# Scan stage of a hybrid block: accumulations, one drive and ScalarE's copies in another order, and a sixth state by scaled copies

## The chip, the cores and the metric

One core of a Trainium2 chip runs the kernel. Its engines work side by side and meet at semaphores: TensorE (PE, with PEld for its weight loads), VectorE (DVE), ScalarE (ACT), GpSimd (POOL) and SyncE (SP, which here only starts DMAs). Each engine carries out its own list of instructions in order. The metric is the device time of one execution in microseconds; the kernel before took 2151.79 us (median of three runs, 2151.43 to 2154.67).

## The reference, cut to what matters

The block is attention, a mixture of experts, two layers of a selective state space model ("mamba") and a mixture of experts again, on 4 x 1024 tokens of 128 channels. The change touches the mamba part alone:

```python
def _selective_scan(u, dt, A, Bm, Cm, Dvec):
    dA = jnp.exp(dt[..., None] * A)
    dBu = dt[..., None] * Bm[:, :, None, :] * u[..., None]
    def step(h, xs):
        dA_t, dBu_t, C_t = xs
        h = dA_t * h + dBu_t
        y = jnp.einsum('bdn,bn->bd', h, C_t)
        return (h, y)
    ...
    return jnp.swapaxes(ys, 0, 1) + u * Dvec
```

There are 256 inner channels (two halves of 128) and 16 states a channel. In each layer a short convolution, a silu, a projection to the rows B, C and dt and a softplus come ahead of this scan, and a gate (z) and an output projection behind it.

## The kernel before, in words

The scan stage is the function `mamba()`. It works on 16 units: a unit is one layer of two, one of two streams and one stretch of 512 tokens. Units 0, 1, 2, 4, 6, 8, 10 and 12 are of the first layer, the others of the second. Units that continue a stretch before them (2, 4, 7, 9, 10, 12, 14, 15) start from a kept column, and their scans take some 0.06 us longer; behind step 6 of units 4, 6, 8, 10, 12, 14 and 15 DVE adds the second layer's output of the unit before (L2341, L168). A unit has 16 steps, one for each state n, so a step is G = 16 U + n. What one step needs:

- the decay exp(dt A): ACT writes it for both halves (`decays`, L2087), several steps ahead, into a ring of eight;
- the drive dt u B, which is made in one of three ways. For nine of the 16 states PE spreads the row B over the partitions into a PSUM bank (`rows_b`, L1840, two matmuls), and DVE multiplies it there by dt u (`drive`, L2308, two instructions). For the states in `ACROSS` (five: 2, 5, 8, 11, 14) ACT multiplies the turned dt u by a column of B (`scale`, L2107, four instructions of 128x256), and PE turns the product back into the bank (`upright`, L1865, eight transposes). For the states in `AWAY` (4 and 12) POOL multiplies dt u by rows of B that a DMA has spread (`drive`, L2261); there the decay, not the drive, goes into the PSUM bank, and ACT writes it only when the bank's last reader is done;
- the scan itself: DVE, two instructions (L2328), one for each half;
- the product with C: POOL, one instruction (L2274, `seen`);
- the sum over states: PE adds the turned product into the two banks Y (`accumulate`, L1882, eight transposes). When state 15 is in, ACT copies Y away (`turn_y`, L2114), PE turns it back (`turn_back`, L1904) and DVE multiplies it by the gate (`gate_y`, L2333, behind the scan of state 4 of the next unit); then PE projects it out (L1912, L1916).

In the same steps the next unit V = U + 1 is got ready: PE's convolution (`convolve`, L1798), ACT's copies of it (`convolved`, L2018), silu with its two table loads (L2024, L2025), PE's rows of B, C and dt (`rows_of`, L1811), ACT's copy and rounding of them (`round_high`, L2048 and L2050, then `round_middle` L2054 and `round_low` L2058), PE's steps of dt (`steps_of`, L1822), ACT's two readings of each (`steps_in`, L2062 and L2063), the softplus (`soft`, L2067 and L2069), POOL's two instructions for dt and dt u (L2282, L2285), PE's turn of dt u (L1857) and ACT's copy of it (L2098). `skipped` (L2042) is u times D, `keep` (L2135) carries a last column to the next stretch.

The order is written out by hand: every engine has one loop over the steps, and tables of numbers say behind which step an instruction stands. `DECAYED[n]` lists the states whose decays stand in step n, `ADDED[n]` the accumulations, `ACROSS_AT` and `AWAY_AT` the step at which a state's copy or drive is made, `Y_COPY`, `SILU`, `DT`, `SOFT` and others the step of one instruction. At step G, PE first fills the bank of state G + 1 for half 0 (`refill(G + 1, 0)`), then accumulates, then fills half 1, then does the rest. The bank of state G + 1 is free when the scan of state G - 1 is done. POOL's product of step G waits for the accumulation of G - 4, DVE's scan of step G for POOL's product of G - 4.

Of the kernel before, what the change touches and what calls it, by code (L numbers as in the profile page):

```python
# [59 lines left out]
NL, DI, NS, TAPS, RANK = 2, 256, 16, 4, 8  # L60
# [19 lines left out]
def hybrid_block_kernel(nc, a, out):  # L80
    ctx = ExitStack()
    with ctx:
# [171 lines left out]
        def ahead_up(pe, made, c, k):  # L254

            at = GU_AT + (k * (NC - 1) + c) * P
            pe.matmul(made.bank(c, k), experts[:, at:at + P], made.cols, start=True, stop=True).then_inc((made.s_first, made.s_up)[k], 1)
# [1364 lines left out]
        def mamba():  # L1622
# [4 lines left out]
            with scope:  # L1627
# [7 lines left out]
                HIST = TAPS - 1  # L1635
                RING, B_RING, SEEN, C_GROUP, C_RING, SCALED = 4, 2, 4, 2, 4, 2
                AWAY = (4, 12)
                AWAY_AT = {15: 4, 6: 12}
                ACROSS = (2, 5, 8, 11, 14)
                ACROSS_AT = {15: 2, 1: 5, 3: 8, 6: 11, 9: 14}  # L1640
                TILES = SEG // P
                DT_ROWS = RANK + 1
                GROUPS = NS // C_GROUP
# [54 lines left out]
                N_UNITS = len(UNITS)  # L1698
                STEPS = N_UNITS * NS
# [11 lines left out]

                CONVOLVED = {15: (0, (0, 1)), 0: (0, (2, 3)), 2: (1, (0, 1, 2)), 3: (1, (3,))}
                GATED = (11, 12)
                Y_COPY, BACK, SILU, OUT, ROWS, DT, SOFT, SKIP, DELTA, DELTA_U, GATE, B_TURN, TURN, DU_TURN, SKIPPED = 2, 4, 4, 5, 6, (7, 8), 9, 11, 9, 11, (9, 12), 12, 13, 14, 8
                DECAYED = [[2, 3], [5], [6], [4], [], [7, 8], [9], [10], [11], [], [13], [12], [14], [15], [NS], [NS + 1]]
                ADDED = [[-2], [-1], [], [0], [1], [2], [3], [4], [5], [6], [7], [8], [9], [10], [11, 12], [13]]

                uses0 = [("turn", 1), ("gate", 0), ("b", 0), ("du", 0)]
                uses1 = [("gate", 0), ("du", 0)]
                for U in range(N_UNITS):  # L1720
                    V = U + 1
# [26 lines left out]
                with nc.Block() as block:  # L1748
# [23 lines left out]
                    def _(pe):  # L1772
# [101 lines left out]
                        def accumulate(G):  # L1874
                            U, n = divmod(G, NS)
                            pe.wait_ge(s_seen, G + 1)
                            if n == 0:
                                wait(pe, s_turned, U)
                            for i in range(TILES):
                                for h in range(HALF):  # L1880
                                    at = i % 2 * DI + h * P
                                    mm = pe.matmul(Y[:, i // 2, at:at + P], seen[:, n % SEEN, h, i * P:(i + 1) * P], ident[:], is_transpose=True,  # L1882
                                                   start=(n == 0 and at == 0), stop=(n == NS - 1), skip_group_check=True)
                            mm.then_inc(s_acc, 1)
# [58 lines left out]
                        for G in range(STEPS):  # L1943
                            U, n = divmod(G, NS)
                            V, W = U + 1, U - 1
                            added = [m for m in ADDED[n] if m >= 0 or U]
                            refill(G + 1, 0)
                            for m in added[0:1]:
                                accumulate(U * NS + m)
                            refill(G + 1, 1)  # L1950
                            if V < N_UNITS:
                                if n in CONVOLVED and n < NS - 1:
# [22 lines left out]
                                turn_delta_u(V)  # L1975
                            if n == SKIP:
                                add_skip(U)
                            for m in added[1:]:
                                accumulate(U * NS + m)
                            if n == GATE[0] and V < N_UNITS:  # L1980
                                gate(V, 0)
                            if n == NS - 1 and U + 2 < N_UNITS:
# [8 lines left out]
                        pe.wait_ge(s_state, (STEPS - 1) * HALF)  # L1991
                        for k in range(2):
                            ahead_up(pe, made, 1, k)
                        accumulate(STEPS - 2)
                        pe.wait_ge(s_state, STEPS * HALF)
                        ahead_up(pe, made, 2, 0)
# [7 lines left out]
                    def _(act):  # L2004
# [55 lines left out]
                        def steps_in(V, h):  # L2060
                            act.wait_ge(s_side0, nth0[f"dt{h}", V] + 1)
                            act.activation(delta[:, V % 2, h, :], SIDE0, ACT.Relu)  # L2062
                            act.activation(delta_u[:, V % 2, h, :], SIDE0, ACT.Abs).then_inc(s_read0, 1)  # L2063
# [122 lines left out]
                        for G in range(STEPS):  # L2186
                            U, n = divmod(G, NS)
                            V, W = U + 1, U - 1
                            for m in DECAYED[n]:
                                if m != AWAY[0] and (m < NS or V < N_UNITS):  # L2190
                                    decays(U * NS + m)
                            if n == Y_COPY and W >= 0:
                                turn_y(W)
                            if V < N_UNITS:
                                if n == Y_COPY:
                                    convolved(V, 0)
                                if n == SILU:
                                    convolved(V, 1)
                                    silu(V)
                            elif n == SILU:  # L2200
                                silu_gate(U)
                            if n == ROWS and W >= 0:
                                projected(W)
                            if V < N_UNITS:
                                if n == ROWS:
                                    round_high(V)
                                if n == DT[0]:
                                    steps_in(V, 0)
                                    round_middle(V)
                                if n == DT[1]:  # L2210
                                    steps_in(V, 1)
                                if n == SOFT:
                                    soft(V)
                                    round_low(V)
# [261 lines left out]
```

## Time and profile before

| | us |
|---|---|
| median of three runs | 2151.79 |
| the profiled execution, its own time | 2155.13 |
| its span | 2153.4 |
| scan stage (DVE's scans), within the span | about 777 to 1592 |
| busy in the whole span: PE, DVE, ACT, POOL | 2010.9, 1497.0, 1201.7, 1441.6 |

The span is the time between the first and the last instruction of the profile; the execution's own time lies 1.7 us above it. A busy share is an average over stages with different limits: in the scan stage four engines are busy for nine tenths of the time, and what matters there is which of them the others wait for. Instructions of DVE and ACT overlap their neighbours by about a tenth of a microsecond, so a step is measured from start to start.

### The profile page before, as it was taken

The numbers are of one execution on the slowest core, as the hardware profiler recorded it, in microseconds if no ns is written. First come the engines' busy times: TensorE is split into PE (matmuls) and PEld (weight loads), VectorE is DVE, ScalarE is ACT, GpSimd is POOL, SyncE is SP. The second block draws the span as 40 slices with busy tenths as digits, with TensorE's granted clock in tenths as the row PEclk, the third lists the DMA queues.
The fourth block names the chain that finished last, engine by engine and source line by source line (L and its number), as shares of the span: only waits on it lengthen the run. The fifth ranks groups of instructions, "written<-read, shape, count | busy, mean of one in ns | idle before, by whom it ended". The sixth has DMA issues, their size and how long they took to land. (4 is left out here: it accounts for less than half of the span.)

```text
span 2153.4 us, 42455 instructions
## 1 busy us (share of the span) xinstructions
PE 2010.9 (93%) x14350; PEld 1539.6 (71%) x14351; DVE 1497.0 (70%) x2749; ACT 1201.7 (56%) x2399; POOL 1441.6 (67%) x972
## 2 busy tenths in 40 slices
PE   7998999999999979889998888898879999999998
PEld 5886448999999536556665555565554489999994
DVE  6887684333333579999999999999976833333335
ACT  5775423222222279998998888889834232222222
POOL 6774005767767259999999998999950067777670
PEclk9999999999999999999989999999899999999999
DMA  8000100000001423332232222322224000000014
GB/s 304 1 0 8 33 1 21 24 24 26 26 24 24 111 97 101 94 104 91 100 96 93 93 96 90 99 91 100 90 103 179 1 22 26 24 26 26 24 24 121
DMA packets 72198, 141.91 MB, mean 66 GB/s; under 512 B 9835, under 2 KB 43629, under 8 KB 69910
## 3 DMA queue, kind: packets, MB, share of 16 engines
q1 hardware_dynamic: 62998, 121.86, 17.4%
q0 software_dynamic: 9088, 18.63, 3.2%
q8 instruction: 61, 1.00, 0.2%
q14 instruction: 51, 0.42, 0.1%
HBM read 123.81 MB, written 16.65 MB: 65 GB/s over the span
## 5 line engine op out<-in xcount | busy, mean ns | idle before, releaser
L2274 POOL TENSOR_TENSOR m_seen<-m_state,experts 128x1024 f32<-128x1024 f32 x256 | 601.2, 2369 | 63.7 <-DVE m_state L2328 56.2
L2328 DVE TENSOR_TENSOR_SCAN m_state<-experts,ps 128x512 f32<-128x512 f32 x448 | 540.2, 1235 | 1.5 <-PE ps L1865 1.3
L1882 PE MATMUL ps<-ident,m_seen 128*128 128x128 f32 x2048 | 283.1, 284 | 35.7 <-POOL m_seen L2274 35.7
L1882 PEld LDWEIGHTS ps<-ident,m_seen 128*128 128x128 f32 x2048 | 247.2, 147 | 74.2 <-POOL m_seen L2274 52.6
L2087 ACT ACTIVATE experts<-delta,experts 128x512 f32<-128x512 f32 x448 | 291.3, 713 | 1.0 <-DVE delta L2354 0.5
L1596 POOL COPY f_weights<-experts 128x1898 f32 x142 | 252.4, 1778 | 23.8 <-issue 23.4
L1419 PE MATMUL ps<-zu,f_weights 128*128 128x128 f32 x1988 | 241.4, 275 | 1.7 <-issue 1.7
L1419 PE MATMUL first_up_ps<-f_xT,f_weights 128*128 128x128 f32 x1988 | 241.4, 275 | 1.7 <-issue 1.7
L1419 PEld LDWEIGHTS first_up_ps<-f_xT,f_weights 128*128 128x128 f32 x1988 | 233.2, 192 | 2.5 <-issue 2.5
L1419 PEld LDWEIGHTS ps<-zu,f_weights 128*128 128x128 f32 x1988 | 233.2, 192 | 2.5 <-issue 2.5
L2308 DVE TENSOR_TENSOR ps<-m_delta_u,ps 128x512 f32<-128x512 f32 x286 | 193.2, 676 | 19.3 <-PE ps L1840 19.1
L1584 POOL DMA_INDIRECT f_xin<-tokens,f_take x71 | 70.8, 997 | 151.4 <-DVE f_take L1123 132.9
L1584 POOL DMA_INDIRECT zu<-tokens,f_take x71 | 70.7, 996 | 148.8 <-DVE f_take L1123 130.2
L1168 DVE TENSOR_TENSOR first_hT<-first_gated,first_up_ps 128x512 f32<-128x512 f32 x71 | 48.9, 688 | 154.9 <-ACT first_gated L1274 151.1
L1168 DVE TENSOR_TENSOR zu<-zu,ps 128x512 f32<-128x512 f32 x71 | 48.9, 688 | 154.9 <-ACT zu L1274 151.1
L1274 ACT ACTIVATE zu<-ps 128x512 f32<-128x512 f32 x71 | 42.4, 597 | 194.8 <-PE ps L1419 156.6
L1274 ACT ACTIVATE first_gated<-first_up_ps 128x512 f32<-128x512 f32 x71 | 42.4, 597 | 194.8 <-PE first_up_ps L1419 194.8
L1840 PE MATMUL ps<-m_parts,m_spread 96*128 96x512 bf16 x288 | 115.3, 405 | 35.1 <-DVE m_state L2328 34.0
L1475 PE MATMUL f_y_ps<-experts,first_hT 128*128 x1136 | 138.5, 275 | 0.5 <-DVE f_yout L1183 0.5
L1475 PE MATMUL ps<-experts,zu 128*128 x1136 | 138.5, 275 | 0.5 <-DVE delta L1183 0.5
L2107 ACT ACTIVATE experts<-experts 128x256 f32<-128x256 f32 x320 | 136.0, 500 | 2.7 <-PE ps L1865 2.2
L1475 PEld LDWEIGHTS ps<-experts,zu 128*128 128x128 f32 x1136 | 132.4, 192 | 0.7 <-issue 0.7
(451 smaller groups left out, 3903.3 us busy)
## 6 DMA issues: line engine op xcount, KB each, us to landing
experts<-m_rows SPq DMA_DIRECT2D x144, 512.0 KB, 3.7
experts<-in_experts SPq DMA_DIRECT2D x17, 1461.0 KB, 19.2
tokens<-f_rows SPq DMA_DIRECT2D x8, 512.0 KB, 4.8
f_rows<-expert_out SPq DMA_DIRECT2D x8, 512.0 KB, 7.1
f_cols<-expert_out SPq DMA_DIRECT2D x8, 512.0 KB, 7.0
out<-X SPq DMA_DIRECT2D x4, 512.0 KB, 3.2
X<-in_x SPq DMA_DIRECT2D x4, 448.0 KB, 5.7
f_xin<-tokens,f_take POOLq DMA_INDIRECT x71
```

Of the source, the lines that this page charges most:

```text
L1168: dve.tensor_tensor(hT[:, s, A], gated[:, A], UP_A, ALU.mult).then_inc(s_hA, 1)
L1419: mm = pe.matmul(up_ps[:, bank + k, col:col + P], weights[:, s, at:at + P], xT[:, s, :], start=True, stop=True)
L1475: mm = pe.matmul(y_ps[:, 0:D], hT[:, 1 - s, c * P:(c + 1) * P], rhs, start=(c == 0), stop=(c == NC - 1))
L1584: pool.indirect_dma_start(xin[:, s, :], None, tokens_out[n], bass.IndirectOffsetOnAxis(ap=take[:, s:s + 1].bitcast(U32), axis=0)).then_inc ...
L1596: pool.tensor_copy(weights[:, s, :], experts[:, ds(where, GU)]).then_inc(s_weights, 1)
L1840: pe.matmul(PB[n % B_RING][:, h, :], spread[:, n * P:(n + 1) * P], parts[:, U % 2, :], start=True, stop=True).then_inc(s_b, 1)
L1882: mm = pe.matmul(Y[:, i // 2, at:at + P], seen[:, n % SEEN, h, i * P:(i + 1) * P], ident[:], is_transpose=True, start=(n == 0 and at == 0) ...
L2087: act.activation(PB[n % B_RING][:, h, :] if n in AWAY else dA[:, n % DECAYS, h, :], delta[:, U % 2, h, :], ACT.Exp, scale=decay[:, lhn:lhn ...
L2107: ins = act.activation(scaled[:, k % SCALED, i, :], across[:, i, :], ACT.Copy, scale=b_across[:, i * NS + n:i * NS + n + 1])
L2274: pool.tensor_tensor(seen[:, n % SEEN], state[:, n % RING], c_rep[:, Q % C_RING, n % C_GROUP, :].unsqueeze(1).to_broadcast([P, HALF, SEG]) ...
L2308: dve.tensor_tensor(PB[n % B_RING][:, h, :], delta_u[:, U % 2, h, :], PB[n % B_RING][:, h, :], ALU.mult).then_inc(s_drive, 1)
L2328: dve.tensor_tensor_scan(state[:, n % RING, h, :], decay_, drive_, before_, ALU.mult, ALU.add).then_inc(s_state, 1)
```

## The change

Six parts:

1. `ACROSS` holds six states (2, 5, 7, 9, 11, 14) in place of five (2, 5, 8, 11, 14). States 7 and 9 are now made by scaled copies on ACT and transposes on PE, state 8 by PE's spread and DVE's product: in each unit two DVE products and two matmuls go, four copies on ACT and eight transposes on PE come. `ACROSS_AT` places the copies in steps 15, 1, 3, 6, 8 and 10.
2. PE accumulates state G - 3 at every step G, between the two refills. Before, states 0 to 11 were added three steps behind, state 12 with state 11 in step 14, and states 13, 14 and 15 two steps behind.
3. ACT's copy of Y moves from step 2 to step 3; the copy of the next unit's convolution (half 0) stays in step 2 and so stands ahead of it.
4. The decays of state 7 move from step 5 to step 4, ahead of the silu, those of the next unit's state 1 from step 15 to step 14.
5. `steps_in` stands ahead of the decays of its step (10 and 11).
6. POOL's drive of state 12 moves from behind step 6 to behind step 4.

```diff
-                AWAY_AT = {15: 4, 6: 12}
-                ACROSS = (2, 5, 8, 11, 14)
-                ACROSS_AT = {15: 2, 1: 5, 3: 8, 6: 11, 9: 14}
+                AWAY_AT = {15: 4, 4: 12}
+                ACROSS = (2, 5, 7, 9, 11, 14)
+                ACROSS_AT = {15: 2, 1: 5, 3: 7, 6: 9, 8: 11, 10: 14}
...
-                Y_COPY, BACK, SILU, OUT, ROWS, DT, SOFT, SKIP, DELTA, DELTA_U, GATE, B_TURN, TURN, DU_TURN, SKIPPED = 2, 4, 4, 5, 6, (7, 8), 9, 11, 9, 11, (9, 12), 12, 13, 14, 8
-                DECAYED = [[2, 3], [5], [6], [4], [], [7, 8], [9], [10], [11], [], [13], [12], [14], [15], [NS], [NS + 1]]
-                ADDED = [[-2], [-1], [], [0], [1], [2], [3], [4], [5], [6], [7], [8], [9], [10], [11, 12], [13]]
+                FIRST_HALF = 2
+                Y_COPY, BACK, SILU, OUT, ROWS, DT, SOFT, SKIP, DELTA, DELTA_U, GATE, B_TURN, TURN, DU_TURN, SKIPPED = 3, 4, 4, 5, 6, (7, 8), 9, 11, 9, 11, (9, 12), 12, 13, 14, 8
+                DECAYED = [[2, 3], [5], [6], [4], [7], [8], [9], [10], [11], [], [13], [12], [14], [15], [NS, NS + 1], []]
+                ADDED_BEHIND = 3
...
-                            added = [m for m in ADDED[n] if m >= 0 or U]
                             refill(G + 1, 0)
-                            for m in added[0:1]:
-                                accumulate(U * NS + m)
+                            if G >= ADDED_BEHIND:
+                                accumulate(G - ADDED_BEHIND)
                             refill(G + 1, 1)
...
-                            for m in added[1:]:
-                                accumulate(U * NS + m)
...
+                        accumulate(STEPS - 3)
                         accumulate(STEPS - 2)
...
+                            if V < N_UNITS and n in DT:
+                                steps_in(V, n - DT[0])
                             for m in DECAYED[n]:
                                 if m != AWAY[0] and (m < NS or V < N_UNITS):
                                     decays(U * NS + m)
                             if n == Y_COPY and W >= 0:
                                 turn_y(W)
                             if V < N_UNITS:
-                                if n == Y_COPY:
+                                if n == FIRST_HALF:
                                     convolved(V, 0)
...
                                 if n == DT[0]:
-                                    steps_in(V, 0)
                                     round_middle(V)
-                                if n == DT[1]:
-                                    steps_in(V, 1)
```

What stands in a row on ACT between the second `steps_in` of a unit and the decays of state 12, which go into PSUM (`ps`), before (L2107 is the scaled copy, L2087 the decay, L2042 `skipped`, L2067 and L2069 the softplus):

```order
L2063 ACTIVATE m_delta_u<-ps 128x512
L2042 ACTIVATE experts<-zu,experts 128x512 x2
L2067 ACTIVATE m_delta_u<-m_delta_u 128x1024
L2069 ACTIVATE m_delta_u<-m_delta_u 128x1024
L2058 ACTIVATE m_parts<-ps 32x512
L2107 ACTIVATE experts<-experts 128x256 x4
L2087 ACTIVATE experts<-delta,experts 128x512 x2
L2087 ACTIVATE ps<-delta,experts 128x512 x2
```

and with the change, where the line numbers of this part are lower by one (L2106 is the scaled copy, L2086 the decay):

```order
L2062 ACTIVATE m_delta_u<-ps 128x512
L2086 ACTIVATE experts<-delta,experts 128x512 x2
L2041 ACTIVATE experts<-zu,experts 128x512 x2
L2106 ACTIVATE experts<-experts 128x256 x4
L2066 ACTIVATE m_delta_u<-m_delta_u 128x1024
L2068 ACTIVATE m_delta_u<-m_delta_u 128x1024
L2057 ACTIVATE m_parts<-ps 32x512
L2086 ACTIVATE experts<-delta,experts 128x512 x2
L2106 ACTIVATE experts<-experts 128x256 x4
L2086 ACTIVATE ps<-delta,experts 128x512 x2
```

One more decay (of state 11) and one more scaled copy (of state 11) now stand between `steps_in` and the decays of state 12.

What stands in a row on PE around the end of a unit, from the turn of dt u in step 14 to the first convolution of the next unit in step 0 (L1882 is the accumulation, L1840 the spread of B, L1798 the convolution), before:

```order
L1857 MATMUL ps<-ident,m_delta_u 128x128 x8
L1882 MATMUL ps<-ident,m_seen 128x128 x8
L1840 MATMUL ps<-m_parts,m_spread 128x512
L1882 MATMUL ps<-ident,m_seen 128x128 x8
L1840 MATMUL ps<-m_parts,m_spread 128x512
L1798 MATMUL ps<-experts 128x512 x2
```

and with the change, where the line numbers of this part are higher by one:

```order
L1858 MATMUL ps<-ident,m_delta_u 128x128 x8
L1841 MATMUL ps<-m_parts,m_spread 128x512
L1883 MATMUL ps<-ident,m_seen 128x128 x8
L1841 MATMUL ps<-m_parts,m_spread 128x512
L1799 MATMUL ps<-experts 128x512 x2
L1841 MATMUL ps<-m_parts,m_spread 128x512
L1883 MATMUL ps<-ident,m_seen 128x128 x8
L1841 MATMUL ps<-m_parts,m_spread 128x512
```

The accumulation that followed the turn of dt u before any refill (state 12, in step 14) is now the one between the two refills of step 15, and state 13 moves to step 0.

## Rows read from the trace of the kernel before

**Rows 1.** The windows view, units 11 to 12: length, busy PE, PEld, DVE, ACT, POOL, PEclk

```profile
1351.40:1402.50 51.10, 44.65 (x252) 29.42 (x251) 48.34 (x52) 45.55 (x84) 46.96 (x21) 0.97 0.31 95
...
1386.00:1390.00 4.00, 4.00 (x14) 2.15 (x13) 2.30 (x3) 4.00 (x10) 4.00 (x3) 0.71 0.31 110
```

**Rows 2.** The timeline of DVE, units 11 and 12: start, us, line, operation, tiles, idle before

```profile
1349.17 2.31 DVE L2328 TENSOR_TENSOR_SCAN m_state<-ps,experts 128x512 f32<-128x512 f32 x2
...
1352.51 1.21 DVE L2328 TENSOR_TENSOR_SCAN m_state<-experts,ps 128x512 f32<-128x512 f32 x1
...
1354.22 1.21 DVE L2328 TENSOR_TENSOR_SCAN m_state<-experts,ps 128x512 f32<-128x512 f32 x1
...
1373.56 1.22 DVE L2328 TENSOR_TENSOR_SCAN m_state<-ps,experts 128x512 f32<-128x512 f32 x1 [0.61 <-ACT ps L2087]
...
1386.87 0.70 DVE L2308 TENSOR_TENSOR ps<-m_delta_u,ps 128x512 f32<-128x512 f32 x1 [1.32 <-PE ps L1840]
...
1389.58 0.70 DVE L2308 TENSOR_TENSOR ps<-m_delta_u,ps 128x512 f32<-128x512 f32 x1 [0.83 <-PE ps L1840]
...
1400.20 2.43 DVE L2328 TENSOR_TENSOR_SCAN m_state<-ps,experts 128x512 f32<-128x512 f32 x2
```

**Rows 3.** The waits of DVE, then ACT, 795 to 1605: total us, times, longest

```profile
DVE ps L2308 <- PE ps L1840: 14.5, 19, 1.6
...
DVE m_state L2328 <- ACT ps L2087: 4.9, 7, 1.4
...
ACT experts L2114 <- PE ps L1882: 22.3, 14, 2.6
...
ACT zu L2018 <- PE ps L1798: 12.9, 14, 1.1
```

**Rows 4.** The timeline of ACT, unit 11

```profile
1348.41 0.69 ACT L2018 ACTIVATE zu<-ps,experts 128x512 f32<-128x512 f32 x1 [0.83 <-PE ps L1798]
...
1357.96 0.58 ACT L2048 ACTIVATE experts<-ps 40x512 f32<-40x512 f32 x1
...
1358.91 1.69 ACT L2107 ACTIVATE experts<-experts 128x256 f32<-128x256 f32 x4
...
1363.52 1.34 ACT L2087 ACTIVATE experts<-delta,experts 128x512 f32<-128x512 f32 x2
...
1372.76 1.28 ACT L2087 ACTIVATE ps<-delta,experts 128x512 f32<-128x512 f32 x2
```

**Rows 5.** The timeline of ACT, units 7 (two rows) and 12 (two rows)

```profile
1152.95 0.59 ACT L2048 ACTIVATE experts<-ps 40x512 f32<-40x512 f32 x1 [0.28 <-PE ps L1811]
...
1167.46 1.29 ACT L2087 ACTIVATE ps<-delta,experts 128x512 f32<-128x512 f32 x2
...
1416.62 0.60 ACT L2062 ACTIVATE delta<-ps 128x512 f32<-128x512 f32 x1 [0.78 <-PE ps L1822]
...
1424.44 1.29 ACT L2087 ACTIVATE ps<-delta,experts 128x512 f32<-128x512 f32 x2
```

**Rows 6.** The timeline of DVE, state 12 of units 7 and 12

```profile
1168.78 1.27 DVE L2328 TENSOR_TENSOR_SCAN m_state<-ps,experts 128x512 f32<-128x512 f32 x1
...
1426.36 1.26 DVE L2328 TENSOR_TENSOR_SCAN m_state<-ps,experts 128x512 f32<-128x512 f32 x1
```

**Rows 7.** The timeline of PE, units 11 and 12

```profile
1354.47 0.38 PE L1840 MATMUL ps<-m_parts,m_spread 96*128 96x512 bf16 x1
...
1355.87 1.91 PE L1811 MATMUL ps<-zu,x_w 128*40 128x512 f32 x4
...
1366.84 0.60 PE L1865 MATMUL ps<-ident,experts 128*128 128x128 f32 x4
...
1386.56 2.76 PE L1798 MATMUL ps<-m_hT,experts 128*128 128x512 f32 x4
...
1438.79 1.88 PE L1798 MATMUL ps<-m_hT,experts 128*128 128x512 f32 x4
```

**Rows 8.** The timeline of POOL, unit 11, step 5

```profile
1355.51 2.37 POOL L2274 TENSOR_TENSOR m_seen<-m_state,experts 128x1024 f32<-128x1024 f32 x1 [1.29 <-DVE m_state L2328]
```

## The prediction

> **What bounds the kernel now.** I read the windows by unit first, then DVE's timeline with its idle times, then the waits, then the other engines at the places that DVE waits for. The windows show a stage without a single bound: between two gates of Y, 51.1 us, DVE is busy 48.3, POOL 47.0, ACT 45.6 and PE 44.7 [rows 1]. So it is not the busy shares that decide, but who is late where. DVE's timeline gives that. I cut a unit into two halves by two scans that can be found easily, since their decay stands in PSUM: half A from the scan of state 4 to that of state 12, half B from there to state 4 of the next unit. In unit 11 half A takes 1373.56 - 1349.17 = 24.4 us and half B 1400.20 - 1373.56 = 26.6 us [rows 2]. In half A DVE waits for ACT alone, at its end: 0.61 us for the decays of state 12. In half B it waits twice for a bank that PE has to fill, 1.32 and 0.83 us, at the turn of the unit. Over the stage these are the two sorts of stall that count: 14.5 us in 19 waits for PE's spread of B and 4.9 us in seven waits for ACT's decays [rows 3].
>
> What ACT does in half A is one chain. It starts with the copy of the convolution at 1348.41, then come the silu, the rows of B, C and dt at 1357.96, and everything up to the decays of state 12 at 1372.76, with no wait in between in unit 11 [rows 4]. In half B ACT has slack: it waits 22.3 us in all for Y to be complete and 12.9 us for the convolution [rows 3].
>
> **The change, part by part.** *The sixth copied state on DVE.* Two products fewer a unit. Two scans with a product between them start 1.71 us apart, while two scans in a row last 2.31 us together [rows 2]; a product so costs 1.71 - 1.16 = 0.55 at least and 0.70 (its own row) at most. I take 0.6, so 1.2 us a unit and 19 us over 16 units. States 7 and 9 lose their product and state 8 gets one, so all of it falls into half A.
>
> *The same on ACT.* Four copies more a unit. Such a group lasts 1.69 us, 1.6 from start to start [rows 4]. Before, two groups stand between the copy of B's rows (step 6) and state 12, for states 11 and 14; now three, for 9, 11 and 14. So 1.6 us more stand in the chain that DVE waits for, in the half in which DVE gets faster by 1.2.
>
> *The same on PE.* For state 7 the spread of B, a row of 0.38, gives way to a turn of 0.60, twice, ahead of the rows of B, C and dt [rows 7]: 0.45 us later. In unit 11 those end at 1355.87 + 1.91 = 1357.78, and ACT takes them up at 1357.96, so they are 0.2 ahead; now ACT starts at 1358.2.
>
> *Decays of state 7 one step earlier.* 1.2 us of ACT (a row of 1.34 for both halves, overlap taken off [rows 4]) leave the stretch between the silu and the rows. Hidden twice over: it lies beside ACT's wait for the convolution, 0.83 us in unit 11 [rows 4], and what it frees behind the silu is spent waiting for the rows of PE. I cost it at nothing; without its cover it is 1.2 us of ACT later or earlier.
>
> *`steps_in` ahead of decays.* PE gets its bank back 1.2 us earlier, but where ACT waits for PE's second step of dt (0.78 in unit 12 [rows 5]) the decays of state 11 no longer fill the time ahead of that wait; they stand behind it, 1.2 us closer to state 12.
>
> *State 12 in half A, by kinds of units.* In units such as 11 (1, 3, 5, 11, 13) the chain from the rows to state 12 is 1372.76 - 1357.96 = 14.8 us and gets 1.6 longer: 1358.2 + 16.4 = 1374.6, and the scan follows 0.8 later as today, at 1375.4 instead of 1373.56: **1.85 us longer** each, 9.3 in all. Unit 0, without the rows' wait, has the 1.6 alone. In units such as 7 (2, 7, 8, 9) ACT starts the rows as PE ends them, so 0.45 later, at 1153.4; 14.5 + 1.6 after that are 1169.5, the scan at 1170.3 instead of 1168.78 [rows 5, 6]: 1.5 longer, 6.0 in all. In units such as 12 (4, 6, 10, 12, 14), which wait for the second step of dt, ACT starts from 1416.62, less 1.2 for DVE's products, plus 0.45 for the turn of state 9: 1415.9; 7.8 up to state 12 before, now 7.8 + 1.6 + 1.2 = 10.6: 1426.5, the scan at 1427.3 instead of 1426.36 [rows 5, 6]: 0.9 longer, 4.5 in all. Unit 15 prepares no unit and gains its 1.2. Together half A is **20.2 us longer**: the saved products come back as waits for state 12, with more on top.
>
> *Accumulations three steps behind throughout.* In half B PE stood at the accumulations of states 12 and 13 until POOL had made their products, and the next bank came late. One step later these products are there; PE no longer stands in front of them. All 19 waits, **14.5 us**, go. What would be late next is POOL's product of state 15, which now has a step more, too.
>
> *Y's copy in step 3.* The accumulation of the next unit's state 0 in the same step now waits for it, and the convolution's last tap is queued behind that. State 15 is accumulated a step later, but ACT has waited 22.3 / 14 = 1.6 us for it each time [rows 3] with the convolution's copy behind; that copy now goes first. Cost nothing; without cover, the copy of 1 us a unit.
>
> *POOL's drive of state 12 in step 4.* POOL stands idle 1.29 us ahead of step 5 and lasts 2.37 us a product [rows 8]; the drive, as long, now fills that gap and the one ahead of step 6. No cost and no gain on the path; if that cover were gone, the products of steps 5 and 6 would come 2.4 us later, and PE adds them three steps behind. SP's next load of spread rows waits for this drive and can only start earlier.
>
> **The sum** is -14.5 + 20.2 = +5.7 us. The profiled execution's own time is 2155.1, so 2160.8 for such an execution; the median of the runs shown is 3.3 lower, and so is the forecast: **2157 us**. The ends of the two unknowns: half A can be as low as -18 (ACT never late, 15 units at 1.2) and as high as +34 (1.6 + 0.45 + 0.2 for an order that waits, in all of 15), half B from -14.5 to 0: 2119 to 2186.
>
> A rule of the Trainium skill speaks for the change and against my reading (Perfetto Trace Analysis, Optimizing Scalar/DVE Operations): if DVE is saturated, moving work to the scalar engine may make sense. By that rule the sum would be the first rival's, below. DVE's 48.3 of 51.1 us [rows 1] agree with its condition; the rule does not ask where in the unit the scalar engine has the time.
>
> **The rivals.** *ScalarE takes the sixth state without loss* (not slower). ACT is idle 5 us of the 51 [rows 1], its longest idle time, ahead of Y's copy, is gone, and it may arrive at state 12 as early as today. Then half A stays as long as it is, half B gives 14.5: **2137 us**, and up to 18 less with the products. Against it: seven units have DVE waiting for ACT already today [rows 3], and the chain has no idle time to shorten. It decides at 0.6 us a unit: if ACT reaches state 12 earlier than I say by more than that, the forecast turns.
>
> *PE at its lower clock* (slower by more). In unit 11 PE's stands at the turn of the unit were followed by a stretch with a granted clock of 0.71 [rows 1], part of it at 1.2 in place of 2.4 GHz: four convolution matmuls took 2.76 us instead of the 1.88 of unit 12 [rows 7]. That is part of the 1.32 and 0.83. If longer waits at state 12 bring PE to the lower clock at the same place, half B keeps its stalls: 2157 + 14.5 = **2172 us**. For it: DVE will stand still longer, and PE with it; against it: PE has slack between states 12 and 15.
>
> *Nothing lands*: the freed products and the new copies cancel in each half, 2152.
>
> **How the numbers follow.** My forecast has a chance of 0.6, with a range of its own from 2150 to 2166; the first rival 0.22, the second 0.13, the last 0.05. A difference of 0.2% (4.3 us) is about what a measurement of this kernel can tell from none. Of the forecast's 0.6, 0.36 lie above that, 0.20 within, 0.04 below; the first rival gives 0.19 faster and 0.03 the same, the second 0.13 slower, the last 0.05 the same. So faster 0.23, same 0.28, slower 0.49. The range reaches from the first rival's time to the second's, 2137 to 2172, and leaves out the products' extra gain and half A's worst.
>
> **What would show it.** In the changed profile DVE's waits for PE's spread should fall from 14.5 us to under 4, and those for ACT's decays rise from 4.9 to 30 or more, 2 to 4 us ahead of state 12 in units such as 11. ACT's wait for Y should shrink or move behind the convolution's copy. I am wrong if DVE's waits at state 12 stay near 5 us, or if its waits for PE stay near 14.

## The result, and the profile after

The changed kernel takes **2159.7 us** (median of six runs, 2156.39 to 2163.16), the kernel before 2150.8 beside it (2146.41 to 2154.67): a ratio of **1.0042 [1.0027, 1.0058]**, slower by 0.4%. The forecast was 2157.

One thing about the two profiles first. The profiled execution of before took 2155.13 us, above its median; that of the change took 2158.78, about its median. So the spans differ by 3.5 us (2153.4 and 2156.9) where the medians differ by 8.9. What follows compares the two profiled executions, place by place; the five microseconds between these differences stay unassigned.

The windows view of the change, from one gate of Y to the next as in [rows 1], and two shorter stretches (length, busy PE, PEld, DVE, ACT, POOL, PEclk):

```profile
1355.90:1406.78 50.88, 45.34 (x258) 30.81 (x257) 47.08 (x51) 47.48 (x88) 46.88 (x21) 0.97 0.29 95
...
1373.60:1378.00 4.40, 4.30 (x24) 4.31 (x25) 4.17 (x4) 4.32 (x8) 2.18 (x2) 0.61 0.72 202
...
1388.90:1392.90 4.00, 3.86 (x17) 2.20 (x18) 4.00 (x6) 4.00 (x9) 3.95 (x3) 1.00 0.42 128
```

and the first convolution at the turn of the unit, from PE's timeline:

```profile
1389.09 1.88 PE L1799 MATMUL ps<-m_hT,experts 128*128 128x512 f32 x4
```

DVE is busy for 1.3 us less than in [rows 1], ACT for 1.9 more, and ACT is now the busier of the two. At the turn of the unit PE has its full clock (1.00, before 0.71), and the first convolution there takes 1.88 us instead of 2.76. A stretch at a lower clock now stands at 1373.6, a place where PE had its full clock before; more on that below.

The waits of DVE, ACT, PE and POOL in the changed kernel, 795 to 1605 (total us, times, longest), to hold against [rows 3]:

```profile
DVE m_state L2326 <- ACT ps L2086: 27.5, 15, 2.9
DVE m_state L2326 <- POOL m_seen L2272: 12.0, 6, 2.0
...
DVE m_state L2326 <- PE ps L1866: 3.5, 5, 1.1
...
ACT experts L2047 <- PE ps L1812: 21.1, 14, 2.1
ACT experts L2113 <- PE ps L1883: 13.5, 7, 2.8
...
PE ps L1866 <- ACT experts L2106: 36.2, 16, 2.4
...
POOL delta L2280 <- ACT m_delta_u L2068: 19.2, 13, 2.2
```

The 14.5 us of waits for PE's spread are gone: no such row is left. Instead DVE waits 27.5 us for ACT's decays of state 12, in 15 of 16 units, and 12.0 more that the profile puts to POOL. ACT waits for Y 13.5 us instead of 22.3, and PE and POOL both wait for ACT.

In the kernel before, the two spreads that DVE waited for in unit 11 [rows 2] stood on PE behind two accumulations, and each of these had waited for POOL's product. From PE's timeline before:

```profile
1382.29 1.09 PE L1882 MATMUL ps<-ident,m_seen 128*128 128x128 f32 x8 [1.21 <-POOL m_seen L2274]
...
1384.61 1.72 PE L1882 MATMUL ps<-ident,m_seen 128*128 128x128 f32 x8 [1.01 <-POOL m_seen L2274]
1386.13 0.63 PE L1840 MATMUL ps<-m_parts,m_spread 96*128 96x512 bf16 x1
```

DVE's timeline around unit 11 (the scan of state 4, states 10 and 11, state 12, state 4 of the next unit), against [rows 2]:

```profile
1353.67 2.31 DVE L2326 TENSOR_TENSOR_SCAN m_state<-ps,experts 128x512 f32<-128x512 f32 x2
...
1373.83 4.55 DVE L2326 TENSOR_TENSOR_SCAN m_state<-experts,ps 128x512 f32<-128x512 f32 x4 [2.03 <-POOL m_seen L2272]
1380.15 1.22 DVE L2326 TENSOR_TENSOR_SCAN m_state<-ps,experts 128x512 f32<-128x512 f32 x1 [1.77 <-ACT ps L2086]
...
1404.43 2.43 DVE L2326 TENSOR_TENSOR_SCAN m_state<-ps,experts 128x512 f32<-128x512 f32 x2
```

Half A now lasts 1380.15 - 1353.67 = 26.5 us (before 24.4), half B 24.3 (before 26.6). In half A DVE stands for 2.03 + 1.77 = 3.8 us where it stood for 0.61: 3.2 more, less 1.1 for two products, makes the 2.1 that the half has grown. ACT's chain in the same unit, against [rows 4]:

```profile
1362.75 0.59 ACT L2047 ACTIVATE experts<-ps 40x512 f32<-40x512 f32 x1 [1.01 <-PE ps L1812]
...
1363.72 1.69 ACT L2106 ACTIVATE experts<-experts 128x256 f32<-128x256 f32 x4
...
1368.52 0.60 ACT L2061 ACTIVATE delta<-ps 128x512 f32<-128x512 f32 x1 [0.21 <-PE ps L1823]
...
1371.94 1.70 ACT L2106 ACTIVATE experts<-experts 128x256 f32<-128x256 f32 x4
1373.54 0.20 ACT L2134 ACTIVATE experts<-m_state 128x4 f32<-128x4 f32 x1
...
1377.65 1.70 ACT L2106 ACTIVATE experts<-experts 128x256 f32<-128x256 f32 x4
...
1379.35 1.29 ACT L2086 ACTIVATE ps<-delta,experts 128x512 f32<-128x512 f32 x2
```

From the rows to the decays of state 12 it is 1379.35 - 1362.75 = 16.6 us instead of 14.8, with three groups of scaled copies in it instead of two, and 0.21 us of waiting.

Over the whole stage, cut at the same scans, in the profiled executions of all kernels of this study (us; A is 16 halves, B is 15; "ratio" is to the kernel before beside it):

| kernel | A | B | ratio, 95% |
|---|---|---|---|
| before | 406.1 | 381.2 | 1 |
| changed | 426.0 | 364.1 | 1.0042 [1.0027, 1.0058] |
| e1, change without the sixth state | 409.8 | 364.1 | 0.9965 [0.9951, 0.9979] |
| e2, sixth state alone | 420.1 | 364.1 | 1.0011 [1.0000, 1.0022] |
| e10, accumulations alone | 406.5 | 363.9 | 0.9952 [0.9939, 0.9966] |
| e6, change, `steps_in` as before | 419.8 | 364.1 | 1.0019 [1.0008, 1.0031] |
| e3, change, copy of 14 behind state 12 | 403.9 | 366.4 | 0.9952 [0.9934, 0.9971] |
| e4, e3 with decays of 13 behind state 12 | 400.7 | 368.7 | 0.9936 [0.9918, 0.9955] |
| e5, change, `keep` ahead of the copies | 426.6 | 364.1 | 1.0054 [1.0033, 1.0074] |
| e7, change, spare copies in half A | 450.9 | 364.1 | 1.0155 [1.0133, 1.0177] |
| e8, change, spare copies in half B | 432.1 | 364.1 | 1.0064 [1.0044, 1.0084] |
| e9, six states, much moved behind state 12 | 379.3 | 384.4 | 0.9923 [0.9909, 0.9938] |
| e11, five states, the same idea | 400.3 | 363.7 | 0.9923 [0.9907, 0.9938] |

### The profile page after: what moved, and what is told of

Its sections match the earlier page's. It is cut to its first block and busy times, and to the rows that moved or that the text cites. A ratio compares the mean times of both kernels' runs of the same rounds, so it can differ in the third digit from the quotient of the medians.

```text
span 2156.9 us, 42727 instructions
## 1 busy us (share of the span) xinstructions
PE 2011.3 (93%) x14446; PEld 1556.0 (72%) x14447; DVE 1476.7 (68%) x2717; ACT 1227.9 (57%) x2463; POOL 1442.1 (67%) x972
## 5 line engine op out<-in xcount | busy, mean ns | idle before, releaser
L2086 ACT ACTIVATE experts<-delta,experts 128x512 f32<-128x512 f32 x448 | 291.2, 711 | 1.0 <-DVE delta L2352 0.5
L1883 PEld LDWEIGHTS ps<-ident,m_seen 128*128 128x128 f32 x2048 | 252.1, 148 | 27.8 <-issue 12.2
L1866 PE MATMUL ps<-ident,experts 128*128 128x128 f32 x768 | 129.1, 295 | 51.5 <-ACT experts L2106 36.2
L2306 DVE TENSOR_TENSOR ps<-m_delta_u,ps 128x512 f32<-128x512 f32 x254 | 171.5, 675 | 6.7 <-PE ps L1841 6.7
L1866 PEld LDWEIGHTS ps<-ident,experts 128*128 128x128 f32 x768 | 93.7, 150 | 101.3 <-ACT experts L2106 55.7
L2106 ACT ACTIVATE experts<-experts 128x256 f32<-128x256 f32 x384 | 162.7, 495 | 2.7 <-PE ps L1866 2.0
```

Source lines behind the costliest of these rows:

```text
L1866: mm = pe.transpose(PB[n % B_RING][:, h, i * P:(i + 1) * P], scaled[:, nth_across[G] % SCALED, i, h * P:(h + 1) * P], ident[:])
L2086: act.activation(PB[n % B_RING][:, h, :] if n in AWAY else dA[:, n % DECAYS, h, :], delta[:, U % 2, h, :], ACT.Exp, scale=decay[:, lhn:lhn ...
L2106: ins = act.activation(scaled[:, k % SCALED, i, :], across[:, i, :], ACT.Copy, scale=b_across[:, i * NS + n:i * NS + n + 1])
L2306: dve.tensor_tensor(PB[n % B_RING][:, h, :], delta_u[:, U % 2, h, :], PB[n % B_RING][:, h, :], ALU.mult).then_inc(s_drive, 1)
```

## The experiments

Two theories went in. **Theory 1** is the prediction's: half B is freed by the order of the accumulations, and half A grows because the sixth state's copies lengthen ACT's chain to state 12. **Theory 2**: half B's stalls end because DVE comes to state 12 later, so that POOL and PE are ahead of it there; the two halves are then one thing.

**e1, the change with the five states of before**

```diff
-                ACROSS = (2, 5, 7, 9, 11, 14)
-                ACROSS_AT = {15: 2, 1: 5, 3: 7, 6: 9, 8: 11, 10: 14}
+                ACROSS = (2, 5, 8, 11, 14)
+                ACROSS_AT = {15: 2, 1: 5, 3: 8, 6: 11, 9: 14}
```

> The changed kernel with the old five copied states (2, 5, 8, 11, 14, at the old steps); accumulations, Y copy, decays and drive in the new order. Half A is from the scan of state 4 to that of state 12, half B from there to state 4 of the next unit; the sums are over 16 and 15 units (before: 406.1 and 381.2, changed: 426.0 and 364.1 us). Theory 1 (the order of the accumulations alone gives half B, the sixth copy alone costs half A): half A 404 to 410, half B 364 to 367, DVE's waits for the spread of B under 4 us, time 12 to 17 us below the kernel before. Theory 2 (half B is short only because DVE, held up at state 12, gives POOL a head start): half A the same 404 to 410, but half B 374 or more, time within 7 us of the kernel before.

Measured: 2142.91 us, half A 409.8, half B 364.1. DVE's waits:

```profile
DVE m_state L2326 <- ACT ps L2086: 10.4, 12, 1.8
```

Half A loses 16.2 of the 19.9 us that the change had added, half B keeps its whole gain: theory 1. The kernel before is beaten by 9 us, where 12 to 17 were expected. The two halves together are 13.4 us shorter; half A came out at the top of its range, since units 4, 10, 12 and 14 now take 27 to 28.4 us there (26.2 to 26.5 before).

**e2, the kernel before with the sixth state alone**

```diff
-                ACROSS = (2, 5, 8, 11, 14)
-                ACROSS_AT = {15: 2, 1: 5, 3: 8, 6: 11, 9: 14}
+                ACROSS = (2, 5, 7, 9, 11, 14)
+                ACROSS_AT = {15: 2, 1: 5, 3: 7, 6: 9, 8: 11, 10: 14}
```

> The kernel before with the six copied states at the new steps, everything else in the old order. Theory 1: half A 422 to 430, half B 376 to 382 with 10 us or more of DVE's waits for the spread of B, time 15 to 22 us above the kernel before. Theory 2: the late state 12 alone frees half B: half A 422 to 430, half B 364 to 368, time 1 to 7 us above.

Measured: 2153.65 us, A 420.1, B 364.1. DVE's waits:

```profile
DVE m_state L2328 <- ACT ps L2087: 25.9, 15, 2.6
DVE m_state L2328 <- issue: 12.1, 9, 1.9
```

Theory 1 missed here: with the old order of accumulations half B is as short as in the change, and of the waits for PE's spread 0.2 us are left. So a late state 12 frees half B too, as theory 2 has it. (Half A, 420.1, lies below the 422 to 430 that both theories had.) At the turn of unit 11 PE now waits for POOL once, 1.00 us ahead of the accumulation of state 13, and no longer ahead of that of state 12:

```profile
1381.88 1.09 PE L1882 MATMUL ps<-ident,m_seen 128*128 128x128 f32 x8 [1.00 <-POOL m_seen L2274]
```

The 12.1 us that the profile puts to "issue" stand, all but 0.2, ahead of state 10, where the change has its 12.0; e5 below takes them up.

**e10, the kernel before with the accumulations and Y's copy alone**

```diff
-                Y_COPY, BACK, SILU, OUT, ...
+                FIRST_HALF = 2
+                Y_COPY, BACK, SILU, OUT, ...
...
-                ADDED = [[-2], [-1], [], [0], [1], [2], [3], [4], [5], [6], [7], [8], [9], [10], [11, 12], [13]]
+                ADDED_BEHIND = 3
...
-                            for m in added[0:1]:
-                                accumulate(U * NS + m)
+                            if G >= ADDED_BEHIND:
+                                accumulate(G - ADDED_BEHIND)
```

(`Y_COPY` goes from 2 to 3; the rest of parts 2 and 3 of the change is in it, too.)

> The kernel before with the accumulations three steps behind and the copy of Y in step 3, and nothing else of the change (five copied states, drive, decays and `steps_in` where they were). State 12 comes no later than before, so nothing else can free half B. Theory 1 (the order of the accumulations alone frees it): half B 364 to 367, half A 403 to 408, DVE's waits for the spread of B under 4 us, time 12 to 18 us below the kernel before. Theory 2 (only a late state 12 frees it): half B 374 or more, time within 7 us of the kernel before.

Measured: 2138.74 us, A 406.5, B 363.9. DVE's waits:

```profile
DVE m_state L2327 <- ACT ps L2086: 5.1, 8, 1.0
DVE ps L2307 <- PE ps L1841: 0.5, 2, 0.3
```

Half A is that of before, half B is free, and state 12 is not late. The time is 10.6 us below the kernel before, a little less than the 12 to 18 expected. Each of the two is therefore enough by itself: the order of the accumulations (e10) or a late state 12 (e2). In the change both are there, and the second pays in half A for what the first gives free. Y's copy, which e10 moves as well, was not tried apart; in the kernel before, each of the 19 waits for PE's spread stands 4 us or more ahead of the copy of Y that follows it.

**e6, the change with `steps_in` behind the decays again**

```diff
-                            if V < N_UNITS and n in DT:
-                                steps_in(V, n - DT[0])
...
+                                    steps_in(V, 0)
                                     round_middle(V)
+                                if n == DT[1]:
+                                    steps_in(V, 1)
```

> The changed kernel with `steps_in` behind the decays of its step, as before. Theory (the decays of state 11 stand behind the wait for PE's second step of dt and so lengthen ACT's chain): half A 419 to 423 in place of 426.0, the gain of about 1 us each in units 4, 10, 12 and 14, almost nothing in the others; time 3 to 8 us below the changed kernel. Rival (ahead of the decays it frees PE's bank and so helps): half A 427 or more, time above the changed kernel.

Measured: 2152.86 us, A 419.8, B 364.1. The order of `steps_in` is 6.2 of the 19.9 us of half A; units 4, 10, 12 and 14 go from 27.25 to 26.25, most of the others lose 0.2 to 0.5, unit 15 stays, and unit 0 grows by 0.7. The rest, 13.7, is as in e2 (14.0): the sixth copy.

**e3 and e4, the work behind state 12.** e3 makes the copy of state 14 one step later, behind the decays of state 12; e4 is e3 and moves the decays of state 13 there as well.

```diff
-                ACROSS_AT = {15: 2, 1: 5, 3: 7, 6: 9, 8: 11, 10: 14}
+                ACROSS_AT = {15: 2, 1: 5, 3: 7, 6: 9, 8: 11, 11: 14}
```

```diff
-                DECAYED = [[2, 3], [5], [6], [4], [7], [8], [9], [10], [11], [], [13], [12], [14], [15], [NS, NS + 1], []]
+                DECAYED = [[2, 3], [5], [6], [4], [7], [8], [9], [10], [11], [], [], [12], [13, 14], [15], [NS, NS + 1], []]
```

> The changed kernel with the copy for state 14 in step 11 in place of 10, so that it stands behind the decays of state 12 on ACT. Theory 1 (half A ends with ACT's chain): state 12 comes up to 1.6 us earlier in 15 units, half A 402 to 410, half B unchanged at 364 to 366, time 16 to 24 us below the changed kernel. Rival (DVE is held in half A by POOL, to which the profile of the change puts 12.0 us ahead of state 10, or by another resource): half A 420 or more, time within 6 us of the changed kernel.

> As the run before, and the decays of state 13 (1.2 us on ACT) also behind those of state 12. Theory 1: if ACT's chain up to state 12 were the whole of half A, another 1.2 us a unit, half A 386 to 394. As DVE also stands 2.0 us ahead of state 10 in six units and up to 1.1 us at state 11 in five, behind work of ACT that this does not move, I expect less: half A 396 to 406, 2 to 8 us below the run before. Rival (POOL or DVE bound by then): the same time as the run before within 2 us.

Measured: 2139.23 us, A 403.9, B 366.4; and 2136.30, A 400.7, B 368.7. DVE's waits in e3:

```profile
DVE m_state L2326 <- issue: 9.0, 9, 2.0
...
DVE m_state L2326 <- POOL m_seen L2272: 6.0, 3, 2.0
DVE m_state L2326 <- PE ps L1866: 4.0, 4, 1.2
DVE m_state L2326 <- ACT ps L2086: 2.7, 8, 0.6
```

All six states, the same instructions, one group of copies moved by one step: 20 us less than the change. What half A had lost came from the place of ACT's work, not from its amount. A little of it comes back in half B, which grows from 364.1 to 366.4 and, in e4, 368.7.

**e5, what the 12.0 us put to POOL are.** In unit 11 DVE's scan of state 10 started at 1373.83. It needs POOL's product of state 6, and POOL stood at that of state 9 by then, having waited for DVE:

```profile
1371.29 2.35 POOL L2272 TENSOR_TENSOR m_seen<-m_state,experts 128x1024 f32<-128x1024 f32 x1 [0.40 <-DVE m_state L2326]
```

But the scan also overwrites state 6, whose last column ACT's `keep` (L2134) copies with that of state 7, and that copy ended at 1373.54 + 0.20 = 1373.74, behind the scaled copies of state 11. e5 puts `keep` ahead of them.

```diff
+                            if n % 2 == 0 and ((U, n - 2) in nth_kept if n else (W, NS - 2) in nth_kept):
+                                keep(*((U, n - 2) if n else (W, NS - 2)))
...
-                            if n % 2 == 0 and ((U, n - 2) in nth_kept if n else (W, NS - 2) in nth_kept):
-                                keep(*((U, n - 2) if n else (W, NS - 2)))
```

> The changed kernel with the copy of a last column (`keep`) ahead of the scaled copy of its step. In the changed kernel DVE stands about 2.0 us ahead of state 10 in the units of an even stretch; the profile puts most of it down to POOL's product, but the scan of state 10 also waits for the copied column of state 6, which ACT makes in step 8 behind the scaled copy of state 11. Theory (ACT's column): the 2.0 us ahead of state 10 go, what is left of the 13.9 us is under 2; but ACT's chain still ends half A, so the waits for the decays of state 12 rise from 27.5 to 38 or more and half A stays at 424 to 427; the time is within 4 us of the changed kernel. Rival (POOL): the waits of 2.0 us ahead of state 10 stay as they are.

Measured: 2160.48 us, A 426.6, B 364.1. DVE's waits:

```profile
DVE m_state L2326 <- ACT ps L2086: 27.2, 15, 3.1
DVE m_state L2326 <- PE ps L1866: 13.2, 16, 1.2
```

No wait for POOL is left, so it was ACT's column. But the time did not move to state 12, where I had expected 38 us or more: most of it stands ahead of the two halves of state 11, where PE's `upright` waits for the same late copies. The timelines of DVE, then ACT and PE in e5, unit 11:

```profile
1371.92 2.33 DVE L2326 TENSOR_TENSOR_SCAN m_state<-experts,ps 128x512 f32<-128x512 f32 x2 [0.53 <-issue]
1374.80 1.22 DVE L2326 TENSOR_TENSOR_SCAN m_state<-experts,ps 128x512 f32<-128x512 f32 x1 [0.54 <-PE ps L1866]
1377.14 1.22 DVE L2326 TENSOR_TENSOR_SCAN m_state<-experts,ps 128x512 f32<-128x512 f32 x1 [1.13 <-PE ps L1866]
1379.84 1.22 DVE L2326 TENSOR_TENSOR_SCAN m_state<-ps,experts 128x512 f32<-128x512 f32 x1 [1.47 <-ACT ps L2086]
```

```profile
1371.63 0.20 ACT L2134 ACTIVATE experts<-m_state 128x4 f32<-128x4 f32 x1
...
1373.48 1.11 PE L1866 MATMUL ps<-ident,experts 128*128 128x128 f32 x4 [2.52 <-ACT experts L2106]
...
1376.10 1.01 PE L1866 MATMUL ps<-ident,experts 128*128 128x128 f32 x4
```

What is left ahead of state 10, 0.53 us, is `keep` again: the scan starts 0.09 us behind its end at 1371.83, as it does in the change (1373.74 and 1373.83). The sum, 0.53 + 0.54 + 1.13 + 1.47 = 3.67, is close to the 3.8 of the change, and half A is as long: one late chain of ACT shows at whichever place meets it first.

**e7 and e8, the same load in either half.** Four spare copies of 128x256 a unit, which nothing reads, ahead of ACT's copies of state 11 (e7, half A) or of state 2 (e8, half B, where `n == 2` stands in place of `n == 11`); the buffer and its semaphore are left out here.

```diff
+                            if n == 11:
+                                wait(act, s_spare, U)
+                                for i in range(TILES):
+                                    ins = act.activation(spare[:, i, :], across[:, i, :], ACT.Copy, scale=b_across[:, i * NS + n:i * NS + n + 1])
+                                ins.then_inc(s_spare, 1)
```

> The changed kernel with one more group of four copies of 128x256 on ACT a unit, into spare memory that nothing reads, ahead of the scaled copy of step 8 (half A). Theory (ACT's chain is half A): 1.6 us longer in 15 units, half A 448 to 452, half B unchanged at 364, time 19 to 26 us above the changed kernel. Rival (ACT has slack in half A, DVE waits for POOL or PE there): half A under 435, time under 9 us above.

> The same four spare copies ahead of the scaled copy of step 15 (half B). Theory (ACT has slack in half B, which the copies use up): half A 426 to 430, half B 364 to 366, ACT's waits for Y (13.5 us) and for the rows of B, C and dt (21.1 us) together 15 us or more shorter, time 0 to 7 us above the changed kernel. Rival (ACT's total work is what counts, wherever it stands): 19 to 26 us above, like the run before.

Measured: e7 2183.49 us, A 450.9; e8 2163.44, A 432.1; B 364.1 in both. In half A the copies cost 24.9 us, on average 1.66 in each of the 15 units that prepare another: their whole length. In half B they cost 6.1, all of it in the half A behind them, of which 3.3 are unit 0's; that is more than the 4 that the expectation allowed (half A 426 to 430). ACT's waits in e8:

```profile
ACT experts L2049 <- PE ps L1814: 16.6, 14, 2.1
...
ACT experts L2120 <- PE ps L1885: 3.1, 6, 1.4
```

Of the change's 13.5 us of waits for Y some 10 are gone, and 4.5 of the 21.1 for the rows: the spare copies filled those.

**e9 and e11, moving more.** e9 is e4 with `steps_in` and `keep` as in e6 and e5, and `skipped` and the skip's transposes later; e11 is e1 with `steps_in` as before and the copy of 14 and the decays of 13 behind state 12. The lines of e9, then of e11, that the others don't have:

```diff
-                Y_COPY, ... SKIP, ... SKIPPED = 3, ... 11, ... 8
+                Y_COPY, ... SKIP, ... SKIPPED = 3, ... 14, ... 12
```

```diff
-                ACROSS = (2, 5, 7, 9, 11, 14)
-                ACROSS_AT = {15: 2, 1: 5, 3: 7, 6: 9, 8: 11, 10: 14}
+                ACROSS = (2, 5, 8, 11, 14)
+                ACROSS_AT = {15: 2, 1: 5, 3: 8, 6: 11, 11: 14}
```

> Six copied states, new accumulations, `steps_in` behind the decays as before, and on ACT the copy of state 14, the decays of state 13 and `skipped` behind the decays of state 12, `keep` ahead of its step's copy (PE adds u D in step 14). About 4 us of ACT's work a unit leave the chain that ends at state 12. Theory (ACT's chain was the bound of half A, next come DVE's own instructions): half A 386 to 398 (DVE without waits would need about 383), half B 364 to 370, time 14 to 24 us below the kernel before. Rival (POOL, with 47 us of work a unit, is the next bound): half A plus half B stay above 768, time less than 14 us below.

> Five copied states with the new order but `steps_in` behind the decays, the copy of state 14 and the decays of state 13 behind those of state 12. Theory: ACT is then early at state 12 in every unit and DVE alone sets half A: half A 399 to 403, half B 364 to 367, no waits for ACT's decays, time 16 to 24 us below the kernel before. Rival (half A is held by PE or POOL too): half A above 405.

Measured: e9 2133.70 us, A 379.3, B 384.4; e11 2131.30, A 400.3, B 363.7. Against before, 2149.34 beside them, that is 15.6 and 18.0 us less; both beat the change by more. The waits of DVE and PE in e9:

```profile
DVE m_state L2327 <- issue: 11.7, 6, 2.5
DVE ps L2307 <- PE ps L1841: 6.9, 12, 1.4
...
PE ps L1779 <- ACT experts L2128: 17.3, 5, 3.6
```

and of ACT in e11:

```profile
ACT ps L2086 <- DVE m_state L2327: 23.0, 23, 9.6
```

In e9 half A is 26.8 us shorter than before and below the 386 to 398 expected, but half B gives 20 back against the floor of 364, where 364 to 370 were expected; most of that lies in units 0, 1, 3 and 5 (27.2 to 28.9 us each). There PE's turn of the next unit's input (L1779) waits for ACT's `normalise` (L2128), with the refills behind it. What DVE itself stands for is `keep` once more, which is queued behind the same `normalise`: all six waits that the profile puts to "issue" end 0.08 to 0.09 us behind a `keep`. In unit 0, from the timelines of DVE and ACT:

```profile
825.35 1.22 DVE L2327 TENSOR_TENSOR_SCAN m_state<-experts,ps 128x512 f32<-128x512 f32 x1 [2.32 <-issue]
...
823.53 1.63 ACT L2128 ACTIVATE experts<-X,experts,rstd 128x128 f32<-128x128 f32 x4
825.07 0.20 ACT L2134 ACTIVATE experts<-m_state 128x4 f32<-128x4 f32 x1
```

In unit 2, which keeps no column, no such wait of DVE stands there; PE waits 3.10 us for `normalise` all the same, and half B is only 0.75 us over its floor. No run moved that `keep`, so this is read from the trace and not tried.

In e11 ACT waits for DVE, not DVE for ACT, and half B stands at its floor. The two halves together come to 763.7 us with six states (e9) and 764.0 with five (e11): the two freed products show in half A of e9, but no kernel here is faster for them. (The two differ in `skipped` and `keep` as well; what e9 would take with its `keep` in a better place is open.)

## Why the prediction was right, and where it was not

*Half A, predicted +20.2, measured +19.9.* By kind: units such as 11 +1.5 to 2.1 (1.85 predicted), such as 7 +1.7 to 1.8 (1.5), such as 12 +0.5 to 1.1 (0.9), unit 0 +0.9 (1.6), unit 15 -1.9 (-1.2). Its reason is shown: e1 and e3 take the length away by taking or moving one group of copies, e7 adds one and pays in full. In unit 11 the rows began 1362.75 - 1353.67 = 9.1 us behind the scan of state 4, before 8.8 [rows 2, 4], so 0.3 later where 0.2 was predicted, and the chain behind them was 1.8 longer, not 1.6.

*`steps_in`* was given 1.2 us in five units, 6.0; e6 measured 6.2, with 1.0 in four of them and the rest spread over the others; that the totals agree so closely is in part luck. *The decays of state 7* at no cost are borne out: e2 leaves them in step 5, and with e6, where they have moved, half A agrees to 0.3 us. *POOL's drive* and *Y's copy* at no cost: e10 has Y's copy and half A as before; the drive was not tried by itself.

*Half B, predicted -14.5, measured -17.1*: to 364.1, the same in seven kernels. The waits of 14.5 us were the larger part of what it had over its floor.

*The step that was half the truth* is "Accumulations three steps behind throughout": that they free half B is shown by e10 (with Y's copy in it), but the prediction added half A's cost and half B's gain as if each needed its own part of the change. e2 shows that the late state 12 alone gives the whole of half B. The sum came out the same, since neither gives more than the floor.

*"2 to 4 us ahead of state 12 in units such as 11"* was a miss of place: 1.77 there, and 2.03 two states earlier, ahead of state 10, where the prediction had no term. So the waits for the decays came to 27.5 us, under the 30 named, and 12.0 more stood in another row.

*The rivals.* "ScalarE takes the sixth state without loss" fell on the point it named: ACT would have had to reach state 12 more than 0.6 us a unit earlier than forecast, and over 16 units half A came out within 0.3 us of the forecast. The rule of the Trainium skill that stood behind it (Perfetto Trace Analysis, Optimizing Scalar/DVE Operations) says that such a move may pay; no run here shows that it did. e3 shows that the loss can be avoided, 20 us less than the change with the same six states; but its ratio is that of e10 with five, 0.9952, and the ratio of e9 with six is that of e11 with five, 0.9923. "PE at its lower clock" fell for half B: the convolution at the turn of unit 11 takes 1.88 us and B is at its floor.

*The size.* The halves' sum moved by +2.8 us, the forecast's by +5.7, the spans by 3.5, the medians by 8.9. Outside the halves, from the first scan to state 4 of unit 0, the change's profile is 2.2 us longer (18.1 and 16.0), for which the prediction had no term. The forecast of 2157 is 2.7 us off the measured 2159.7. That it is so close is in part luck: half B's extra gain, 2.6 us, worked against the offset between profiled executions and medians (before 4.4 us above its median, the change 0.9 below). What made that offset is open.

## What to carry to other kernels

Before work is moved to an engine with idle time, find where in the loop that idle time lies and who waits behind the place: the same four copies cost 24.9 us ahead of the scan that waits, and 6.1 in the other half. When a change has several parts, run each alone; here the part that gained (e10, ratio 0.9952) was hidden behind those that cost. And when an engine is held up at one place, those it waits for at the next can get ahead of it, so that the second stall ends by itself: a gain that two parts of a change can each bring must be counted once.

## What was not expected

- The name that the profile gives to a wait need not be its cause: 12.0 us put to POOL's product were the wait for ACT's copy of four columns (0.20 us long), as e5 showed.
- In unit 11 PE's lower clock moved with the place where PE stood still. At the turn of the unit it is gone together with PE's waits there. It appears behind the wait of 2.43 us for ACT's copies: a granted clock of 0.61 from 1373.6 to 1378.0, a stretch partly at 1.2 GHz, in which the accumulation of eight transposes takes 1.72 us instead of 1.04. In the kernel before, the same place in the unit had its full clock. The window of before, then PE's timeline of the change:

```profile
1368.00:1373.00 5.00, 3.61 (x32) 3.21 (x31) 4.94 (x5) 4.92 (x11) 5.00 (x4) 1.00 0.55 141
```

```profile
1373.69 0.66 PE L1866 MATMUL ps<-ident,experts 128*128 128x128 f32 x4 [2.43 <-ACT experts L2106]
1374.19 1.72 PE L1883 MATMUL ps<-ident,m_seen 128*128 128x128 f32 x8
...
1379.13 1.04 PE L1883 MATMUL ps<-ident,m_seen 128*128 128x128 f32 x8
```

  In unit 11 of the change DVE did not wait there for PE; in e5, where the same transposes take 1.11 and 1.01 us instead of 0.60, DVE does.
- Half B has a floor that no kernel here went below, 363.7 to 364.1 us, some 24.3 a unit: DVE's scans and products in a row with no wait. That is why two causes could each give all of the gain.
